# One batch ahead in a linear attention: an order of work changed on four engines, and blank rows written once instead of twice

## The chip, the cores and the metric

The program runs on one core of a Trainium2 chip. A core has five engines that each take their own list of instructions in order: TensorE (PE in the profile; its weight loads are listed as PEld), VectorE (DVE), ScalarE (ACT), GpSimd (POOL) and SyncE (SP), which here only issues DMAs. Between engines order is kept by semaphores: an instruction adds to one when it is done, and another engine waits for a count. The metric is the device time of one execution in microseconds (us). The kernel before took 1893.66 us, the median of three runs (1888.53 to 1898.19).

## The reference

The model is one layer chain on `x` of 16 batches, 256 tokens, 128 features, float32:

```
x = x + attn_a(layernorm(x))    # linear attention, 4 heads, 64 memory slots
x = x + ffn(layernorm(x))       # attention of 16 heads, then 8 experts, one per token
x = x + attn_b(layernorm(x))    # causal attention with a position bias
x = x + ffn(layernorm(x))       # the same weights again
```

What matters here is `attn_a`, and the experts in `ffn`. For each batch of `attn_a`:

```
q, k, v = silu(conv4(x @ Wq)), silu(conv4(x @ Wk)), silu(conv4(x @ Wv));  q, k = rope(q, k)
s = clip(x @ Ws, -32, 32);  E = exp(s);  Z = cumsum(E)      # what the scan over tokens comes to
ok = (q against all earlier k, weighted by E) / Z           # "reading of keys"
p  = softmax(ok) / Z
o  = (p against all earlier E, weighted by v)               # "reading of values"
o  = o * rsqrt(mean(o*o) + eps) * gnorm * silu(x @ Wg)      # the gate
x  = x + o @ Wo                                             # output projection, residual
```

For the experts every token goes to the one expert whose logit is largest. The kernel does not run all eight on every token: it sorts the tokens by expert into a table in DRAM, rounds each expert's part up to blocks of 128 rows, and runs 40 blocks.

## The kernel before

The five engines' programs are written by hand. Stage 1 is the linear attention (`gla_*`), from 24 to 502 us of the trace. Then come the attention of the first feed-forward layer (`attn_*`, run `f1`), its experts (`moe_*`, run 0), the attention with bias and the second feed-forward's attention (`b`, `f2`), and the experts again (run 1).

In stage 1 a step works on three batches at once: `a` is at its tail (gate, output projection, residual), `b` in its second half (reading keys and values), `c` in its first half (layer norm, projections, rotation, E, Z). `gla_steps` (line 247) writes out the first two and last two steps and loops over the rest, two steps in a pass. What each engine does in a step, and in what order, is the body of `step` in `gla_vector` (365), `gla_gpsimd` (403), `gla_scalar` (422) and `gla_tensor` (592). The functions that they call, by engine:

- DVE: `layer_norm` (statistics at 267, aggregates at 271, then a wait for POOL's `rstd`, then the normalised rows `g_xn` at 275), `residual` (363), `read_keys` (281 to 285, ending in what the exponential of the softmax reads), `clip` (290), `silu_gate` (305), `softmax` (295 to 301, ending in `g_pv`), `silu_qk` (310, 313), `mask_values` (336), `mask_keys` (328), `squares` (343 to 347), `sums` (332, a reciprocal of Z for the whole batch), `gate` (351 to 358).
- POOL: two instructions for the layer norm's `rstd` (407, 410), two for the gate's (414, 417).
- PE: `read_keys` (470, 483, 486), `turn_gated` (582), `turn_x` (503, the transposes of `g_xn`), `project_out` (588), `turn_keys` (495), `project` (511 for s and gate, 516 for q, k, v), `turn_p` (470 again, the transposes of `g_pv`), `sums` (530 to 532), `read_values` (463, 464), `rotate` (536), `turn_v` (541), `keys` (463, 464), `out` (558, 561), `turn_out` (568).
- ACT: copies out of PSUM and the exponentials; `g_xnT` is at 434, `g_oT` at 431, E at 448.

Three waits matter below. `project` waits for the reciprocal of the batch before (`G["rz"]`), since that frees the PSUM bank it writes. `turn_p` waits for the residual of batch `a` (`G["x"]`), since it writes the bank that the output projection filled. `residual` waits for `project_out` (`G["y"]`).

The sorted table is `row_sorted` in DRAM: per expert a region of CAP = 33 x 128 rows of 257 floats, and 128 rows of blanks behind the last. A blank row has the number of no token, so that what an expert makes of it is dropped on the way out. Each token's row is sent there by an indirect DMA of POOL (`dispatch`, 943), the last two when the last batch is routed. Before, the blank rows that fill up each expert's last block are written in each of the two expert stages: `route_vector` works out where each expert's rows end (`m_pad`, 1578, 1581), SP reads the eight numbers one by one and issues eight DMAs from the SBUF tile `blank` (1745), and waits for them (`padded`, 1748) before the first block is read back (1751).

Of the kernel before, what the change touches and what calls it, by code (L numbers as in the profile page):

```python
# [7 lines left out]
F32 = mybir.dt.float32  # L8
# [6 lines left out]
P = 128  # L15
# [28 lines left out]
ROUTE = 16  # L44
# [22 lines left out]
def build(nc, io):  # L67
    with ExitStack() as ctx:
# [76 lines left out]
        m_pad, m_pad_u = sb("m_pad", [P, NE]), sb("m_pad_u", [P, NE], U32)  # L145
# [23 lines left out]
        row_sorted = nc.dram_tensor("row_sorted", (NE * CAP + P, XW), F32, kind="Internal").ap()  # L169
# [52 lines left out]
        padded = ctx.enter_context(nc.semaphore("r_padded"))  # L222
# [24 lines left out]
        def gla_steps(eng, step):  # L247

            step(None, None, 0, 1)
            step(None, 0, 1, 0)  # L250
            with eng.Fori(0, B // 2 - 1) as i:
                for k in range(2):
                    step(i * 2 + k, i * 2 + (k + 1), i * 2 + (k + 2), 1 - k)
            step(B - 2, B - 1, None, 1)
            step(B - 1, None, None, 0)

        def gla_vector(dve):
# [6 lines left out]
            def layer_norm(c):  # L264
# [5 lines left out]
                for t in range(TB):  # L270
                    nc.vector.bn_aggr(g_mv[:, 2 * t:2 * t + 2], g_st[:, 6 * t:6 * t + 6]).then_inc(G["mv"].sem, 1)
                dve.wait_ge(G["rstd"].sem, G["rstd"].at(c, 1))
# [92 lines left out]
            def step(a, b, c, r):  # L365
# [3 lines left out]
                if first:  # L369
                    layer_norm(c)  # L370
                if tail:
                    residual(a)
                if second:
                    read_keys(b, r)
                if first:
                    clip(c)
                    silu_gate(c, q)
                if second:
                    softmax(b, r)
                if first:  # L380
                    silu_qk(c)
                if second:
# [19 lines left out]
        def gla_gpsimd(pool):  # L402
            def step(a, b, c, r):
                if c is not None:
                    pool.wait_ge(G["mv"].sem, G["mv"].at(c, TB))
                    pool.sem_inc(passed, 1)
                    nc.gpsimd.tensor_scalar(g_ve[:, :, None], v3(g_mv[:], TB, 1, 2), EPS, None, ALU.add).then_inc(G["ve"].sem, 1)
                    pool.wait_ge(G["ve"].sem, G["ve"].at(c, 1))
# [12 lines left out]
        def gla_scalar(act):  # L421
            def step(a, b, c, r):
                q, tail, second, first = 1 - r, a is not None, b is not None, c is not None
                if second:
# [3 lines left out]
                    nc.scalar.copy(g_sc[:], ps[4][:]).then_inc(G["okt"].sem, 1)  # L428
                if tail:
                    act.wait_ge(G["oT"].sem, G["oT"].at(a, 1))  # L430
                    nc.scalar.copy(g_oT[:], ps[7][:, 0:T]).then_inc(G["oTs"].sem, 1)
                if first:
                    act.wait_ge(G["xT"].sem, G["xT"].at(c, 1))
                    nc.scalar.copy(g_xnT[:, PAD:], ps[3][:, 0:T]).then_inc(G["xnT"].sem, 1)
# [26 lines left out]
        def gla_tensor(pe):  # L461
# [130 lines left out]
            def step(a, b, c, r):  # L592
# [1366 lines left out]
```

## Time and profile before

| what | us |
|---|---|
| median of 3 runs (lowest, highest) | 1893.66 (1888.53, 1898.19) |
| the profiled execution | 1885.99 |
| its span, first to last instruction | 1884.1 |
| PE, DVE, ACT, POOL busy over the span | 1478.3, 1125.5, 727.8, 578.4 |
| mean granted TensorE clock, as a share of full speed | 0.869 |

The profiled execution is 7.7 us below the median of the timed runs. Busy time is summed over all stages; no engine is busy throughout, and what a change in one stage is worth has to be read in that stage. In the rows below, a timeline row is: start in us, duration in us, engine, line of the kernel, operation, output tile, input tile, size, count, and in brackets how long the engine sat idle before it and what it then waited for. Rows of equal instructions that follow each other are merged, and the duration covers all of them. Some tiles share memory: `a_ks` and `a_qs` in stage 1 are second copies of `g_E`, `g_rz`, `g_v`, `g_sg` and `g_A`.

### The profile page before, as it was taken

How to read it: one execution, taken by the hardware profiler on the slowest of the kernel's cores; microseconds unless marked ns; L12 is line 12 of the kernel's file. 1: busy time of each engine (PE TensorE's matmuls, PEld its weight loads, DVE VectorE, ACT ScalarE, POOL GpSimd, SP SyncE). 2: the span in 40 equal slices, each digit the busy share in tenths (PEclk: the TensorE clock that was granted, in tenths of full speed). 3: DMA queues.
4: the chain of work that ended last, by engine and by line, in shares of the span. 5: the costliest groups of instructions: out<-in, count | busy, mean ns of one | idle time of the engine just before them, and what ended most of it. 6: DMA issues, size and time to landing. Idle time of an engine off the chain costs nothing.

```text
span 1884.1 us, 40497 instructions
## 1 busy us (share of the span) xinstructions
PE 1478.3 (78%) x12180; PEld 908.5 (48%) x12181; DVE 1125.5 (60%) x3020; ACT 727.8 (39%) x1508; POOL 578.4 (31%) x1059
## 2 busy tenths in 40 slices
PE   3778778778347888887597599999998888888498
PEld 2556555556224444443376255555544444444276
DVE  2667676666457877773243356555667777874243
ACT  0212212211116655564242044444446655556143
POOL 1010010110224555543144223222323555542144
PEclk9889888889559989997698589999989988999599
DMA  6000000000043343330223433333334343430221
GB/s 199 1 1 0 0 0 0 0 0 0 20 93 82 88 95 82 91 73 19 69 77 101 101 70 78 79 77 79 85 78 90 81 92 87 95 86 16 62 81 55
DMA packets 125180, 116.80 MB, mean 62 GB/s; under 512 B 17255, under 2 KB 107885, under 8 KB 125028
## 3 DMA queue, kind: packets, MB, share of 16 engines
q1 hardware_dynamic: 119396, 102.28, 23.5%
q0 software_dynamic: 5632, 12.63, 1.9%
q8 instruction: 78, 1.28, 0.3%
q14 instruction: 74, 0.61, 0.1%
HBM read 61.06 MB, written 53.65 MB: 61 GB/s over the span
## 4 chain that ended last, share of the span: by engine, by line
PE 45%; DVE 11%; issue 7%; POOL 3%; SPq 3%; DMA 3%; ACT 1%; DVEq 0%; POOLq 0%; ACTq 0%
PE ps L1329 5%; PE ps L1635 4%; PE ps L1649 4%; PE ps L1333 3%; PE ps L1273 3%; PE ps L1278 3%; PE ps L1349 3%; DVE g_e L748 2%; PE ps L1246 2%; PE ps L1640 2%; DVE a_nm L748 2%; PE ps L1363 2%; PE ps L1285 2%; PE ps L1280 1%; PE ps L1247 1%
## 5 line engine op out<-in xcount | busy, mean ns | idle before, releaser
L1153 ACT ACTIVATE a_P<-ps 128x512 f32<-128x512 f32 (+1 forms) x384 | 215.4, 565 | 262.7 <-PE ps L1300 142.3
L748 DVE TENSOR_REDUCE a_nm<-ps 128x2 f32<-128x512 f32 x256 | 168.8, 683 | 74.7 <-PE ps L1285 71.1
L752 DVE TENSOR_REDUCE g_e<-ps 128x3 f32<-128x384 f32 x256 | 138.3, 555 | 122.1 <-PE ps L1288 120.4
L748 DVE TENSOR_REDUCE g_e<-ps 128x2 f32<-128x512 f32 x256 | 168.6, 682 | 52.3 <-PE ps L1285 51.1
L1278 PE MATMUL ps<-a_ks,a_qs 54*128 54x256 bf16 x384 | 108.3, 297 | 74.0 <-DVE a_nm L748 36.3
L954 POOL TENSOR_SCALAR a_ve<-a_mv 128x2 f32<-128x2 f32 x112 | 24.6, 219 | 382.8 <-DVE a_mv L693 377.0
L1278 PEld LDWEIGHTS ps<-a_ks,a_qs 54*128 54x128 bf16 x384 | 35.7, 95 | 155.6 <-DVE a_nm L748 65.3
L414 POOL TENSOR_SCALAR g_sv<-g_ss 128x8 f32<-128x8 f32 x16 | 3.2, 197 | 345.6 <-DVE g_ss L347 345.6
L1293 PE MATMUL ps<-a_qs,a_ks 57*128 57x256 bf16 x384 | 107.1, 290 | 2.5 <-ACT a_P L1153 1.2
L1285 PE MATMUL ps<-a_ks,a_qs 54*128 54x256 bf16 x384 | 107.7, 296 | 0.0
L1300 PE MATMUL ps<-a_qs,a_ks 57*128 57x256 bf16 x384 | 105.1, 284 | 0.0
L943 POOL DMA_INDIRECT row_sorted<-a_row,a_pr x64 | 65.6, 1024 | 126.7 <-DVE a_pr L678 117.0
L1153 ACT ACTIVATE g_rt<-ps 128x512 f32<-128x512 f32 (+1 forms) x96 | 53.9, 561 | 117.7 <-PE ps L1300 73.0
L1273 PE MATMUL ps<-later_k,identb 128*128 128x256 bf16 x256 | 76.5, 301 | 20.7 <-DMA a_ks<-qk_parts 8.7
L1635 PE MATMUL ps<-m_w,g_o 128*128 x160 | 88.3, 635 | 1.6 <-issue 0.7
L957 POOL TENSOR_TENSOR a_rs<-a_ve,neg_half 128x2 f32<-128x2 f32 x112 | 82.3, 735 | 20.7 <-POOL a_ve L954 20.7
L516 PE MATMUL ps<-g_xnT,g_wc 128*128 128x256 f32 x384 | 88.4, 387 | 0.0
L516 PEld LDWEIGHTS ps<-g_xnT,g_wc 128*128 128x128 f32 x384 | 75.8, 197 | 16.9 <-issue 4.5
L1681 ACT ACTIVATE g_o<-ps,a_colsf 128x128 f32<-128x128 f32 x80 | 36.6, 457 | 114.7 <-PE ps L1627 114.7
L1273 PE MATMUL ps<-later_q,identb 128*128 128x256 bf16 x256 | 73.3, 286 | 7.8 <-DMA a_qs<-a_mT 4.5
L1158 ACT COPY g_A<-ps 128x512 f32<-128x512 f32 x96 | 56.0, 583 | 47.3 <-PE ps L1333 47.2
L1712 DVE COPY g_ek<-ps 128x512 f32<-128x512 f32 x40 | 27.7, 692 | 76.2 <-PE ps L1640 74.2
(324 smaller groups left out, 4738.0 us busy)
## 6 DMA issues: line engine op xcount, KB each, us to landing
qk_parts<-a_pt SPq DMA_DIRECT2D x192, 96.0 KB, 2.3
qk_parts<-a_pt SPq DMA_DIRECT2D x288, 64.0 KB, 2.1
a_qs<-qk_parts SPq DMA_DIRECT2D x72, 192.0 KB, 3.6
a_ks<-qk_parts SPq DMA_DIRECT2D x72, 192.0 KB, 4.2
g_A<-row_sorted SPq DMA_DIRECT2D x40, 128.5 KB
g_B<-row_sorted SPq DMA_DIRECT2D x40, 128.5 KB
g_wc<-qk_parts SPq DMA_DIRECT2D x24, 192.0 KB, 3.9
g_cw<-qk_parts SPq DMA_DIRECT2D x24, 192.0 KB, 4.4
```

The costliest lines, as they stand in the source:

```text
L516: ins = nc.tensor.matmul(out, g_wc[:, (n * KS + s) * P:(n * KS + s + 1) * P], g_xnT[:, s:s + T], start=(s == 0), stop=(s == KS - 1))
L748: nc.vector.tensor_reduce(a_nms[r % 2].rearrange("p (t h) -> p t h", t=TB)[:, :, slot(h)], ps[h % 2][:].rearrange("p (t c) -> p t c", t=TB ...
L752: nc.vector.tensor_reduce(a_m3s[r % 2][:, 3 * slot(h):3 * slot(h) + 3], ps[h % 2][:, 0:CAUSAL].rearrange("p (t c) -> p t c", c=P), AXX, AL ...
L957: nc.gpsimd.tensor_tensor(a_rs[li][:], a_ve[li][:], neg_half[:, 0:TB], ALU.pow).then_inc(S[f"rstd{li}"].sem, 1)
L1153: nc.scalar.activation(a_P[h % NP][:, 0:W], ps[2 + h % 2][:, 0:W], ACT.Exp).then_inc(S["PT"].sem, 1)
L1273: nc.tensor.matmul(out[:, P:CAUSAL], identb[:], later[:], start=True, stop=False)
L1278: nc.tensor.matmul(out[:, 0:T], q[:, 0:P], kk, start=True, stop=True)
L1285: nc.tensor.matmul(out[:, T:2 * T], q[:, P:T], kk, start=True, stop=True).then_inc(S["S"].sem, 1)
L1293: nc.tensor.matmul(out[:, 0:T], kk[:, 0:P], q, start=True, stop=True)
L1300: nc.tensor.matmul(out[:, T:2 * T], kk[:, P:T], q, start=True, stop=True).then_inc(S["ST"].sem, 1)
L1329: nc.tensor.matmul(bank[col:col + VA, c:c + T], va[:, 0, h, :], a_P[h % NP][:, 0:T], start=True, stop=not ffn)
L1635: nc.tensor.matmul(ps[r][:], m_zT[r], m_w1[:, bass.ds(e * HID, HID)], start=True, stop=True).then_inc(M["h"].sem, 1)
```

## The change

There are two parts.

In stage 1 a step now works on four batches. A new role `d` is one batch ahead of `c`: the layer norm of `d` (split into `statistics` and `normalise`) is done within the step before the one that projects it. On DVE `statistics(d)` stands ahead of the softmax and `normalise(d)` behind `silu_qk(c)`; `residual(a)` goes from ahead of `read_keys(b)` to behind the softmax. On PE `turn_x(c)` and `turn_keys(b)` go ahead of `turn_gated(a)`, and `project_out(a)` goes from ahead of `project(c)` to behind it. On ACT the copy of `g_xnT` goes ahead of that of `g_oT`. The first three and last four steps are written out, and the loop makes six passes instead of seven.

For the experts there are two tables, one for each run. SP fills both whole with blanks at the start of the program, 16 DMAs of 4224 rows and two of 128, and the eight small DMAs of each run, the numbers they needed and the wait for them go. POOL waits for all 18 fills before the first feed-forward's attention.

```diff
@@ gla_steps
-            step(None, None, 0, 1)
-            step(None, 0, 1, 0)
-            with eng.Fori(0, B // 2 - 1) as i:
+            step(None, None, None, 0, 0)
+            step(None, None, 0, 1, 1)
+            step(None, 0, 1, 2, 0)
+            with eng.Fori(0, B // 2 - 2) as i:
                 for k in range(2):
-                    step(i * 2 + k, i * 2 + (k + 1), i * 2 + (k + 2), 1 - k)
+                    step(i * 2 + k, i * 2 + (k + 1), i * 2 + (k + 2), i * 2 + (k + 3), 1 - k)
...
@@ gla_vector, step
                 if tail:
                     gate(a, q)
-                if first:
-                    layer_norm(c)
-                if tail:
-                    residual(a)
                 if second:
                     read_keys(b, r)
                 if first:
                     clip(c)
                     silu_gate(c, q)
+                if d is not None:
+                    statistics(d)
                 if second:
                     softmax(b, r)
+                if tail:
+                    residual(a)
                 if first:
                     silu_qk(c)
+                if d is not None:
+                    normalise(d)
...
@@ gla_tensor, step
                 if second:
                     read_keys(b, r)
+                if first:
+                    turn_x(c)
+                if second:
+                    turn_keys(b)
                 if tail:
                     turn_gated(a)
                 if first:
-                    turn_x(c)
+                    project(c)
                 if tail:
                     project_out(a)
-                if second:
-                    turn_keys(b)
-                if first:
-                    project(c)
                 if second:
                     turn_p(b)
...
@@ moe_sync
-            sp.wait_ge(MR["route"].sem, MR["route"].at(run, 3))
-            for e in range(NE):
-                first = sp.value_load(m_pad_u[0:1, e:e + 1], min_val=0, max_val=NE * CAP - P)
-                sp.dma_start(row_sorted[bass.ds(first, P), :], blank[:]).then_inc(padded, 16)
             sp.wait_ge(MR["route"].sem, MR["route"].at(run + 1, 0))
             sp.wait_ge(S["sent"].sem, S["sent"].at(RUN[f"f{run + 1}"] + B, 0))
-            sp.wait_ge(padded, 16 * NE * (run + 1))
...
@@ block.sync
-            sp.dma_start(row_sorted[NE * CAP:, :], blank[:]).then_inc(zeroed, 16)
+            for rows in row_sorted:
+                for e in range(NE):
+                    sp.dma_start(rows[e * CAP:(e + 1) * CAP, :].rearrange("(n p) c -> p n c", p=P),
+                                 blank[:, None, :].to_broadcast([P, CAP // P, XW])).then_inc(zeroed, 16)
+                sp.dma_start(rows[NE * CAP:, :], blank[:]).then_inc(zeroed, 16)
...
@@ block.gpsimd
-            pool.wait_ge(zeroed, 16)
+            pool.wait_ge(zeroed, 16 * 2 * (NE + 1))
```

PE in the second step of a loop pass, from the gated rows' transposes to those of `g_pv` (lines 582 to 470 before), with the PSUM banks as `ps` and a number. Before:

```order
L582 MATMUL ps7<-ident,g_o 128x128 x2
L500 ISA
L503 MATMUL ps3<-ident,g_xn 128x128 x2
L588 MATMUL ps7<-g_wo,g_oT 128x128 x2
L495 MATMUL ps5<-ident,g_sc 128x128 x4
L507 REGISTER_ALU
L508 ISA
L511 MATMUL ps1<-g_wsg,g_xnT 128x384
L511 MATMUL ps2<-g_wsg,g_xnT 128x384
L516 MATMUL ps0<-g_xnT,g_wc 128x256 x8
L516 MATMUL ps3<-g_xnT,g_wc 128x256 x4
L470 MATMUL ps7<-ident,g_pv 128x128 x4
```

The same place on PE now, where lines are some six higher:

```order
L506 ISA
L509 MATMUL ps3<-ident,g_xn 128x128 x2
L501 MATMUL ps5<-ident,g_sc 128x128 x4
L588 MATMUL ps7<-ident,g_o 128x128 x2
L513 REGISTER_ALU
L514 ISA
L517 MATMUL ps1<-g_wsg,g_xnT 128x384
L517 MATMUL ps2<-g_wsg,g_xnT 128x384
L522 MATMUL ps0<-g_xnT,g_wc 128x256 x8
L522 MATMUL ps3<-g_xnT,g_wc 128x256 x4
L594 MATMUL ps7<-g_wo,g_oT 128x128 x2
L476 MATMUL ps7<-ident,g_pv 128x128 x4
```

The transposes of `g_xn` and of the keys stand ahead of those of the gated rows, so that one matmul group alone is left between the gate and the projections; the output projection stands behind the projections, between them and the transposes of `g_pv`.

DVE in the first step of a loop pass, from the layer norm to the keys (267 to 283 before):

```order
L267 BN_STATS g_st<-x 128x6
L268 ISA
L271 BN_AGGR g_mv<-g_st 128x2 x2
L272 REGISTER_ALU
L275 TENSOR_SCALAR g_xn<-x,g_mv,g_rs 128x128 x2
L363 ISA
L363 TENSOR_TENSOR x<-x,ps7 128x256
L279 REGISTER_ALU
L281 TENSOR_TENSOR g_ok<-ps5,a_ks0 128x512
L283 TENSOR_REDUCE g_mx<-g_ok 128x8
```

DVE now, later in the same step, from the aggregates to the normalised rows:

```order
L272 BN_AGGR g_mv<-g_st 128x2 x2
L299 TENSOR_REDUCE g_sm<-g_ek 128x8
L301 RECIPROCAL g_sm<-g_sm 128x8
L303 TENSOR_TENSOR g_ek<-g_ek,g_sm 128x512
L305 TENSOR_TENSOR g_pv<-g_ek,a_ks0 128x512
L367 ISA
L367 TENSOR_TENSOR x<-x,ps7 128x256
L314 SCALAR_TENSOR_TENSOR g_qkv<-g_e,ps0 128x512
L316 REGISTER_ALU
L317 TENSOR_TENSOR g_qk<-g_qkv,cos 128x512
L276 REGISTER_ALU
L279 TENSOR_SCALAR g_xn<-x,g_mv,g_rs 128x128 x2
```

Four instructions of the softmax now lie between the aggregates and their use, and the residual is the first thing behind `g_pv`.

## Rows read from the trace of the kernel before

**Rows 1.** Windows: PE, PEld, DVE, ACT, POOL busy; PEclk, DMA share, GB/s.

```profile
22.00:26.00 4.00, 0.00 (x0) 0.00 (x0) 2.52 (x14) 0.00 (x0) 0.77 (x2) 1.00 1.04 369
30.00:34.00 4.00, 4.00 (x12) 2.60 (x12) 1.02 (x4) 0.45 (x2) 0.00 (x0) 1.00 1.05 289
60.00:500.00 440.00, 329.85 (x1876) 239.17 (x1876) 297.02 (x571) 83.97 (x194) 42.37 (x60) 0.86 0.00 0
908.00:916.50 8.50, 0.00 (x0) 0.00 (x0) 3.03 (x12) 0.00 (x0) 1.97 (x2) 0.50 0.41 139
```

**Rows 2.** Timeline of one step of stage 1, from the reciprocal to the projections.

```profile
244.15 3.35 DVE L332 RECIPROCAL a_ks<-ps 128x512 f32<-128x512 f32 x1
...
248.37 0.43 DVE L358 TENSOR_TENSOR g_o<-g_o,g_sg 128x256 f32<-128x256 f32 x1
248.71 0.48 DVE L267 BATCH_NORM_STATS2 g_st<-x 128x6 f32 x2
...
248.85 0.44 PE L582 MATMUL ps<-ident,g_o 128*128 128x128 f32 x2 [1.73 <-DVE g_o L358]
...
250.94 0.60 DVE L275 TENSOR_SCALAR g_xn<-x,g_mv,g_rs 128x128 f32 x2 [1.35 <-POOL g_rs L410]
...
251.59 0.69 PE L503 MATMUL ps<-ident,g_xn 128*128 128x128 f32 x2 [2.31 <-DVE g_xn L275]
...
252.07 1.06 PE L588 MATMUL ps<-g_wo,g_oT 128*128 128x128 f32 x4
...
253.28 0.42 DVE L363 TENSOR_TENSOR x<-x,ps 128x256 f32 x1 [1.75 <-PE ps L588]
...
253.78 1.74 PE L511 MATMUL ps<-g_wsg,g_xnT 128*128 128x384 f32 x4
```

**Rows 3.** Timeline, the same step from there to the next reciprocal.

```profile
255.36 5.35 PE L516 MATMUL ps<-g_xnT,g_wc 128*128 128x256 f32 x24
...
260.68 0.66 PE L470 MATMUL ps<-ident,g_pv 128*128 128x128 f32 x4
...
261.02 0.62 ACT L448 ACTIVATE g_E<-g_sc 128x512 f32<-128x512 f32 x1
...
261.79 0.67 PE L530 MATMUL ps<-g_E,tri 128*128 128x256 f32 x2 [0.45 <-ACT g_E L448]
...
264.20 1.02 DVE L336 TENSOR_TENSOR g_B<-ps,tri 128x384 f32<-128x384 f32 x2 [1.63 <-PE ps L464]
...
271.95 3.35 DVE L332 RECIPROCAL g_rz<-ps 128x512 f32<-128x512 f32 x1
```

**Rows 4.** Timeline, single rows of three other steps.

```profile
225.49 2.23 PE L511 MATMUL ps<-g_wsg,g_xnT 128*128 128x384 f32 x4
...
449.41 0.60 DVE L275 TENSOR_SCALAR g_xn<-x,g_mv,g_rs 128x128 f32 x2 [1.34 <-POOL g_rs L410]
...
452.26 2.76 PE L511 MATMUL ps<-g_wsg,g_xnT 128*128 128x384 f32 x4
...
471.87 3.35 DVE L332 RECIPROCAL a_ks<-ps 128x512 f32<-128x512 f32 x1
...
479.73 0.69 DVE L281 TENSOR_TENSOR g_ok<-ps,a_ks 128x512 f32<-128x512 f32 x1 [0.43 <-PE ps L495]
```

**Rows 5.** Timeline of the first expert stage's start: SP's and POOL's DMAs.

```profile
908.24 8.29 SPq L1745 DMA_DIRECT2D row_sorted<-blank  x8
909.47 0.97 POOL L943 DMA_INDIRECT row_sorted<-a_row,a_pr  x1 [0.31 <-issue]
919.78 3.68 SPq L1751 DMA_DIRECT2D g_A<-row_sorted  x4
```

**Rows 6.** SP's wait on the blanks (total, times, longest); landing of POOL's two DMAs.

```profile
SPq L1748 <- DMA row_sorted<-blank: 4.5, 2, 2.4
...
DMA to landing us min/median/max: 3.3/3.4/3.6
```

**Rows 7.** Timeline, SP at the start of the program.

```profile
21.42 9.70 SPq L1792 DMA_DIRECT2D row_sorted<-blank  x1
```

More of the change, by code:

```diff
@@ L43 @@
 MASKED = -1e30
-ROUTE = 16
+ROUTE = 14
 CAP = NT * P + P
@@ L167, in build @@
         loaded_experts = ctx.enter_context(nc.semaphore("loaded_experts"))
-        row_sorted = nc.dram_tensor("row_sorted", (NE * CAP + P, XW), F32, kind="Internal").ap()
+        row_sorted = [nc.dram_tensor(f"row_sorted{run}", (NE * CAP + P, XW), F32, kind="Internal").ap() for run in range(2)]
         x_between = nc.dram_tensor("x_between", (NT * P, D), F32, kind="Internal").ap()
@@ L262, in each, with statistics @@
                 return row[:, :, None].to_broadcast([P, TB * GH, n])
-            def layer_norm(c):
+            def statistics(c):
                 xt = [x[:, bass.ds(c * T + t * D, D)] for t in range(TB)]
@@ L271, in layer_norm, with normalise @@
                     nc.vector.bn_aggr(g_mv[:, 2 * t:2 * t + 2], g_st[:, 6 * t:6 * t + 6]).then_inc(G["mv"].sem, 1)
+            def normalise(c):
+                xt = [x[:, bass.ds(c * T + t * D, D)] for t in range(TB)]
                 dve.wait_ge(G["rstd"].sem, G["rstd"].at(c, 1))
@@ L421, in gla_scalar, with step @@
         def gla_scalar(act):
-            def step(a, b, c, r):
+            def step(a, b, c, d, r):
                 q, tail, second, first = 1 - r, a is not None, b is not None, c is not None
@@ L428, in step @@
                     nc.scalar.copy(g_sc[:], ps[4][:]).then_inc(G["okt"].sem, 1)
+                if first:
+                    act.wait_ge(G["xT"].sem, G["xT"].at(c, 1))
+                    nc.scalar.copy(g_xnT[:, PAD:], ps[3][:, 0:T]).then_inc(G["xnT"].sem, 1)
                 if tail:
@@ L590, in project_out, with step @@
                 ins.then_inc(G["y"].sem, 1)
-            def step(a, b, c, r):
+            def step(a, b, c, d, r):
                 q, tail, second, first = 1 - r, a is not None, b is not None, c is not None
@@ L595, in step @@
                     read_keys(b, r)
+                if first:
+                    turn_x(c)
+                if second:
+                    turn_keys(b)
                 if tail:
@@ L941, in dispatch @@
             pool.sem_inc(passed, 1)
+            rows = row_sorted[0 if S is A["f1"] else 1]
             for t in range(TB):
                 nc.gpsimd.indirect_dma_start(
-                    out=row_sorted, out_offset=bass.IndirectOffsetOnAxis(ap=a_pr[r][:, t:t + 1], axis=0),
+                    out=rows, out_offset=bass.IndirectOffsetOnAxis(ap=a_pr[r][:, t:t + 1], axis=0),
                     in_=a_row[r][:, t * XW:(t + 1) * XW], in_offset=None).then_inc(S["sent"].sem, 16)
@@ L1756, in moe_sync @@
                     sp.wait_ge(m_out[r % RY], out_count(p - RZ, r % RY))
-                    sp.dma_start(m_z[r], row_sorted[bass.ds(first, P), :]).then_inc(m_in[r], 16)
+                    sp.dma_start(m_z[r], row_sorted[run][bass.ds(first, P), :]).then_inc(m_in[r], 16)
         def outputs_done(sp, run):
```

48 lines of the change are left out of this document (21 added, 27 removed).

## The prediction

> **What bounds the kernel now.** I first read the table of windows, to see whether any engine or the DMA fills the stages that the change touches. From 60 to 500 us, nearly all of stage 1, PE is busy 329.85 of 440 us and DVE 297.02, the granted clock is 0.86 of full, and the DMA moves nothing [rows 1]. So no engine fills the stage; a chain of waits that runs through several engines sets its pace, and transfers put there meet no other transfers. Then I read the timeline of one step. The normalised rows come at 250.94 and seven steps later at 449.41 [rows 2, 4]: (449.41 - 250.94) / 7 = 28.35 us a step.
>
> The chain of that step is as follows [rows 2]. The reciprocal starts at 244.15 and holds DVE for 3.3 us. The gate's three products follow and end at 248.80. PE turns the gated rows (248.85, 0.44). DVE only now takes the statistics of the next batch (248.71), POOL makes its `rstd`, and the rows are normalised at 250.94, after 1.35 us of idle DVE. PE turns them at 251.59, having stood 2.31 us, then does the output projection, then the keys' transposes, and starts to project at 253.78. That is 9.63 us behind the reciprocal. The rest runs from the projections to the next reciprocal, 253.78 to 271.95 or 18.17 us [rows 2, 3]. In two other steps it is 225.49 to 244.15, or 18.66, and 452.26 to 471.87, or 19.61 [rows 2, 4]. It differs with the clock: the same four passes of L511 took 1.74, 2.23 and 2.76 us. The mean of the three is 18.8, and 9.6 + 18.8 = 28.4 agrees with the pace.
>
> The second place is the start of an expert stage, which I read in the timeline of SP and POOL. SP issues the eight blanks from 908.24 to 916.53, waits 2.4 us for the last to land, and issues the first read at 919.78 [rows 5, 6]. The tokens' rows were long there: POOL issued the last at 909.47, and it landed at most 3.6 us later [rows 5, 6].
>
> **The change, stage 1: what goes.** With the rows normalised a step early, the transposes of `g_xn` and of the keys lie beside the reciprocal, where PE stood idle for 1.73 us before the gated rows [rows 2]. What still has to come between reciprocal and projections is the gate (to 248.80) and one group of transposes (248.85 + 0.44 = 249.29). The other wait of `project`, for the reciprocal itself, is over at 247.5. So the projections start 5.14 us behind the reciprocal instead of 9.63: 4.49 us less.
>
> **What comes.** Behind the projections PE now has the output projection, then DVE the residual, and the transposes of `g_pv` wait for that, since they write its PSUM bank. Before, they began at 260.68, when the projections ended at 260.71 [rows 3]. The output projection took 1.06 us at 253 us [rows 2]. A stretch at half clock is my reading of that: the two transposes of `g_xn` just before it took 0.69, those of the gated rows 0.44 in a stretch before. At full clock half of it is 0.53. Then 0.15 from PE to DVE (252.07 + 1.06 = 253.13 to 253.28), 0.42 for the residual and 0.04 back: 1.14 us, or 1.7 at half clock. Part of it is covered. The next group on PE waits for E and began 0.45 us after the `g_pv` transposes ended (260.68 + 0.66 = 261.34 to 261.79, idle for ACT [rows 3]), and this gap closes. So 1.14 - 0.45 = 0.7 us stays on the path at full clock, 1.2 at half. I take 0.75. Queued behind the waiting transposes on PE are the sums, the reading of values and the rotation, and all move by it; on DVE `silu_qk` stands behind the residual and moves by about as much.
>
> The moved layer norm is still done in full. From the statistics to the normalised rows it took 2.23 us, 248.71 to 250.94, of which 0.48 are the statistics and 1.35 idle DVE waiting for POOL [rows 2]; so at most 0.9 us (2.23 - 1.35) now stand ahead of the softmax and push `g_pv`. But the keys' part of the softmax starts at once behind the gate, which is 0.5 us ahead of the projections instead of behind their start, and `g_pv` was ready when the projections ended. With the output projection and the residual still to come (1.14 us), it is no longer last. POOL's part has the softmax's four instructions to hide behind instead of the 1.35 us. The normalised rows stand in front of `mask_values`, before which DVE idles 1.63 us [rows 3], so 0.60 + 0.42 fits there; without this cover it would cost 0.6.
>
> **Sum for stage 1.** A step: 5.14 + 18.8 + 0.75 = 24.7 us instead of 28.35, which is 3.65 less. There are 15 changes from one batch to the next: 54.8 us. The last batch has nothing to project, but its keys are turned before the gated rows: its softmax can start right behind the gate, at 471.87 + 4.65 + 0.04 = 476.56, instead of 479.73 [rows 4]: 3.2 us. Together 58.0. With the remaining stretch at its shortest and longest, 18.17 and 19.61, and the added piece 0.7 to 1.2, a step is 24.0 to 25.95, and the stage gains 2.4 x 15 to 4.35 x 15, plus 3.2: 39 to 68 us.
>
> **The experts.** SP's first read then waits for the tokens' rows: 909.47 + 3.6 = 913.07. From the end of SP's old wait (916.53 + 2.4 = 918.93) to the read it took 0.85, so the read goes out at 913.92 instead of 919.78: 5.9 us. PE's first transposes wait for that read alone. There are two such stages with the same pattern: 11.8 us. At least it is 10 (a landing some 0.9 us later), at most 13 (a little over 3.3). The two removed DVE instructions are off the path.
>
> **The blanks.** 2 x (8 x 4224 + 128) rows of 1028 bytes are 69.7 MB. The trace has no transfer of this size. When the DMA was full it moved 369 and 289 GB/s; the eight blanks of an expert stage, of just such rows, went at 139 GB/s with 0.41 of the engines, or 339 when full [rows 1]. So they take 189 to 241 us; I take 206, by the nearest row. They begin when the expert weights are through, about 31 us (the small blank's issue at 21.42 was held for 9.70 [rows 7]), and end between 220 and 272 us. Who waits for them is POOL, behind its part of stage 1, and SP's next DMAs, which wait for the end of stage 1 anyway: now 502 us, then some 444. So the cover is about 170 us and they cost nothing. While the DMA was full from 30 to 34 us PE was busy all the time [rows 1], so I charge no slower engines either; bounds below under the rivals.
>
> By the Trainium skill ("DMA: Bandwidth & Descriptors", section "Queues, rings and completion order"), each DMA engine takes turns between the queue rows that have work, a packet at a time, and one row is the runtime's own, for refills among other things. By that rule code for the engines does not stand behind the blanks in SP's queue; it shares, and the sum stays.
>
> **All in all.** 58.0 + 11.8 = 69.8 us less than the profiled execution's 1885.99 gives 1816. The median of the runs lies 7.7 us higher, at 1893.66; the same gain from there is **1824 us**, my prediction.
>
> **Rivals.**
> (1) *The clock stays up.* With less idle PE in a step, the projections could run at full clock each time. L511's longest, 2.76 us, I read as all at half clock [rows 4], so at full it takes 1.38, and the shortest stretch, 18.17 with 1.74 of it L511, becomes 17.8. A step is 5.14 + 17.8 + 0.7 = 23.64: 4.71 x 15 + 3.2 + 11.8 = 85.7 us, 1808. For it: PE stood still for 1.7 and 2.3 us around the gated rows and only the first is left. Against it: the stretch between is now filled with short groups of transposes, and the clock also fell in other places of the step. The Trainium skill ("TensorE: Matmul & The Clock Gate", Part 1) has the full clock as what activity releases and idle time takes back, which speaks for it. Chance 0.13.
> (2) *A smaller gain.* The added wait for the residual lands at half clock, the stretch is as long as the longest seen, and code that the written-out steps need is held up behind the blanks. One issue was held 9.70 us behind a full queue [rows 7]; three such steps and the first loop pass would lose up to 39 us. Then 39 + 11.8 - 20 (half of that) = 31, 1863; without the loss of code 1843. For it: three steps are now written out while the DMA is full. Against: the rows at 30 us, where PE runs on. Chance 0.13 for above 1842 and still faster.
> (3) *The blanks are not done in time, and it is slower.* POOL and SP then start the first attention late, and each microsecond beyond 444 counts. It is slower than before once they end after 444 + 70 = 514 us, at under 69.7 MB / 483 us = 144 GB/s, 2.3 times slower than the nearest row; at 120 GB/s they end at 612 and the time is 1824 + 168 = 1992. For it: long runs of such writes to DRAM are not in the trace. Against: every row with a full DMA. Chance 0.04.
> (4) *The change does not do what it says in stage 1*: another wait keeps the projections where they are, say the residual's bank or the copy of `g_xnT`, which now stands behind the scores' copy on ACT. Then only 11.8 us are won, 1882. Against: that copy needs only transposes that now lie beside the reciprocal, and the residual of the step before is half a step old by then. Chance 0.03.
>
> **How the numbers follow.** The forecast has 0.67, with its own range of 1812 to 1842. The range that should hold the time 8 times in 10 takes in rival 1 and, by the spread of the runs before (5 us either way), reaches from 1804 to 1846. A measurement of this kernel tells half a per cent, some 9 us, from no change. Slower by more than that is rival 3, 0.04; within it, rival 4 in part and what lies between, 0.02; faster 0.94.
>
> **What would show it.** In the profile after: normalised rows every 24 to 25 us; the projections 5.1 us behind the reciprocal, held by the gated rows' transposes; PE's transposes of `g_pv` waiting for the residual instead of `g_pv`; no idle DVE before normalising; the DMA full from 31 to some 240 us and then empty; the first read of an expert stage 4.5 us behind the last dispatch's issue instead of 10.3. It is wrong if the DMA is still busy at 400 us, if steps last over 26 us, or if the attention stages, whose code is the same, take another time than before by more than a few microseconds.

## The result, and the profile after

The changed kernel takes 1807.34 us, the median of four runs (1798.07 to 1810.55). The kernel before, measured beside it, takes 1891.1 (1887.01 to 1898.19). The ratio is 0.9567, with a 95% interval of 0.9532 to 0.9602. The profiled execution took 1810.55 us with a span of 1808.7; it was 1885.99 and 1884.1 before.

Two pieces of the page after: busy time by engine, and the DMA in 40 slices of 45 us.

```profile
PE 1464.4 (81%) x12180; PEld 894.6 (49%) x12181; DVE 1120.0 (62%) x3016; ACT 729.2 (40%) x1508; POOL 578.5 (32%) x1059
...
DMA  9999990001433433301225333333334333330122
GB/s 280 293 290 285 296 287 17 0 1 29 88 87 88 98 81 88 88 16 41 80 72 122 73 83 84 75 79 81 87 80 88 84 85 83 86 87 14 43 84 56
```

The engines do about the same work as before (PE was busy 1478.3 us); the kernel got shorter because they wait less. The DMA is full for six slices, then empty until the first attention. The last fill landed at 277.5 us, and stage 1's last residual now starts at 431.4 instead of 502.2.

One fast step, in the timeline of the changed kernel; it answers to [rows 2, 3]:

```profile
214.44 3.35 DVE L336 RECIPROCAL a_ks<-ps 128x512 f32<-128x512 f32 x1
217.34 0.69 PE L509 MATMUL ps<-ident,g_xn 128*128 128x128 f32 x2
218.65 0.43 DVE L362 TENSOR_TENSOR g_o<-g_o,g_sg 128x256 f32<-128x256 f32 x1
219.14 0.44 PE L588 MATMUL ps<-ident,g_o 128*128 128x128 f32 x2 [0.39 <-DVE g_o L362]
219.43 1.53 PE L517 MATMUL ps<-g_wsg,g_xnT 128*128 128x384 f32 x4
220.79 5.35 PE L522 MATMUL ps<-g_xnT,g_wc 128*128 128x256 f32 x24
225.66 0.69 DVE L305 TENSOR_TENSOR g_pv<-g_ek,a_ks 128x512 f32<-128x512 f32 x1
225.98 0.61 PE L594 MATMUL ps<-g_wo,g_oT 128*128 128x128 f32 x4
226.73 0.42 DVE L367 TENSOR_TENSOR x<-x,ps 128x256 f32 x1 [0.37 <-PE ps L594]
227.30 0.63 PE L476 MATMUL ps<-ident,g_pv 128*128 128x128 f32 x4 [0.71 <-DVE x L367]
227.76 0.60 PE L536 MATMUL ps<-g_E,tri 128*128 128x256 f32 x2
228.39 0.60 DVE L279 TENSOR_SCALAR g_xn<-x,g_mv,g_rs 128x128 f32 x2
230.11 1.02 DVE L340 TENSOR_TENSOR g_B<-ps,tri 128x384 f32<-128x384 f32 x2 [1.12 <-PE ps L470]
237.85 3.35 DVE L336 RECIPROCAL g_rz<-ps 128x512 f32<-128x512 f32 x1
```

Read it against the old step in three pieces. From the reciprocal to the projections: 219.43 - 214.44 = 4.99 us, where it was 9.63. PE's idle time in front of the gated rows is 0.39 us, and the wait for the normalised rows is gone, since `g_xn` was made at the end of the step before (228.39 is the next one). From the projections to the sums: 8.33 us, where it was 8.01; here PE waits 0.71 us for the residual. From the sums to the next reciprocal: 10.09, as before (10.16). So this step is 23.41 us.

Not every step is like that. Windows of the changed kernel over three steps in a row (from reciprocal to reciprocal); the columns are those of [rows 1]:

```profile
214.44:237.85 23.41, 21.15 (x124) 15.04 (x124) 19.33 (x39) 5.70 (x14) 2.75 (x5) 0.93 1.10 294
237.85:261.26 23.41, 19.57 (x124) 14.27 (x124) 19.34 (x39) 5.60 (x14) 2.76 (x5) 1.00 1.08 286
261.26:286.20 24.94, 21.07 (x124) 15.12 (x124) 19.39 (x40) 5.77 (x14) 2.78 (x5) 0.93 0.54 143
```

The first and the third have the same granted clock, 0.93 on average, yet one lasts 23.41 us and the other 24.9 (its window ends 0.04 us behind the next reciprocal's start). What differs is where the slow clock lies. Two windows of the same trace:

```profile
214.44:217.34 2.90, 2.76 (x17) 1.68 (x17) 2.90 (x2) 0.20 (x1) 1.64 (x2) 0.52 1.11 290
266.45:269.10 2.65, 2.65 (x6) 1.42 (x6) 1.44 (x3) 1.00 (x2) 0.00 (x0) 0.50 1.08 300
```

In the first step TensorE runs mostly at 1.2 GHz (a granted clock of 0.52; 2.4 GHz is 1.00) while DVE does its reciprocal; PE is not waited for there, and the time costs nothing. In the third it falls to 1.2 GHz just as the projections begin. The four passes of L517 take 2.76 instead of 1.53 us, and they are on the path:

```profile
265.97 0.69 PE L588 MATMUL ps<-ident,g_o 128*128 128x128 f32 x2 [1.70 <-DVE g_o L362]
266.45 2.76 PE L517 MATMUL ps<-g_wsg,g_xnT 128*128 128x384 f32 x4
```

PE had stood 1.70 us before it. In the second step it had stood 1.63 us at the same place, and the projections ran at full clock (1.53 us): such a wait lets the clock fall, but not every time. Of the twelve steps from the fourth on, four are such long ones (24.87 to 25.02); the mean over the 15 changes of batch is 23.82, where it was 28.38.

The waits by line say the same. Before, PE waited 61.2 us in 16 times for the normalised rows (L503) and 45.3 in 16 for the gate (L582). After (us in total, times, longest):

```profile
PE ps L509 <- DVE g_xn L279: 27.0, 1, 27.0
PE ps L588 <- DVE g_o L362: 23.2, 16, 5.0
PE ps L476 <- DVE x L367: 13.2, 15, 3.4
```

Of the first wait only that of the very first batch is left, the second is halved, and the third is new: 61.2 + 45.3 - 27.0 - 23.2 - 13.2 = 43.1 us less. Stage 1 gained 70.8, so these waits are not all of it.

The first expert stage's start, which answers to [rows 5]:

```profile
840.22 0.97 POOL L950 DMA_INDIRECT row_sorted<-a_row,a_pr  x1 [0.30 <-issue]
844.02 3.77 SPq L1750 DMA_DIRECT2D g_A<-row_sorted  x4
```

The read goes out 3.80 us behind the last dispatch, in the second run 4.00; it was 10.31 and 9.92.

The span's 75.4 us of gain: stage 1 gives 70.8 (68.3 in the 15 steps, 3.0 in the last batch, less 0.55 at the start), the two reads 6.5 and 5.9. Against it the stretch between the first read and the second run's last dispatch is 7.4 us longer (855.0 against 847.6); of the pieces around it, that from stage 1 to the first dispatch is 1.5 us longer and that behind the second read 1.1 shorter. That stretch has the same code in both kernels.

### The profile page after: what moved, and what is told of

Read it like the earlier page. It is cut to its first block, busy times and chain, and to the rows that moved or that the text cites. A ratio compares the mean times of both kernels' runs of the same rounds, so it can differ in the third digit from the quotient of the medians.

```text
span 1808.7 us, 40341 instructions
## 1 busy us (share of the span) xinstructions
PE 1464.4 (81%) x12180; PEld 894.6 (49%) x12181; DVE 1120.0 (62%) x3016; ACT 729.2 (40%) x1508; POOL 578.5 (32%) x1059
## 4 chain that ended last, share of the span: by engine, by line
PE 47%; DVE 12%; issue 7%; DMA 3%; POOL 3%; SPq 3%; ACT 2%; DVEq 0%; POOLq 0%; ACTq 0%
PE ps L1336 5%; PE ps L1639 4%; PE ps L1653 4%; PE ps L1340 3%; PE ps L1280 3%; PE ps L1285 3%; PE ps L1356 3%; PE ps L1253 2%; DVE g_e L754 2%; PE ps L1644 2%; DVE a_nm L754 2%; PE ps L1370 2%; PE ps L1292 2%; PE ps L1287 1%; PE ps L1254 1%
## 5 line engine op out<-in xcount | busy, mean ns | idle before, releaser
L1336 PE MATMUL ps<-g_pv,a_va 128*32 128x256 f32 x192 | 70.4, 454 | 0.0
```

The costliest lines, as they stand in the source:

```text
L1336: nc.tensor.matmul(bank[col:col + VA, c:c + T], va[:, 0, h, :], a_P[h % NP][:, 0:T], start=True, stop=not ffn)
```

## The experiments

The theory at this point: in stage 1 the gain has two parts, a shorter chain and a slow clock that lies at another place; the blanks cost nothing because they end before stage 1 does; the rest is the earlier read. The rivals: the blanks slow stage 1 down and the order gains more than shown; or the order of one engine alone makes the gain.

**The order alone** (two parts of the change taken apart). The tables and blanks are those of before (the lines are against the changed kernel):

```diff
-        row_sorted = [nc.dram_tensor(f"row_sorted{run}", (NE * CAP + P, XW), F32, kind="Internal").ap() for run in range(2)]
+        row_sorted = nc.dram_tensor("row_sorted", (NE * CAP + P, XW), F32, kind="Internal").ap()
...
+            dve.wait_ge(done, at(1))
+            nc.vector.tensor_tensor(m_pad[:], m_cnt[:], region[:], ALU.add).then_inc(done, 1)
```

> The order of stage 1 alone is changed; the blanks are written as before. Theory (the two parts add, and the blanks neither slow nor speed stage 1): stage 1 ends 70.8 us earlier as in the changed kernel, its step is 23.8 us, and the expert stages' starts stay 10 us behind the dispatch: 1891 - 71 = 1820, or some 12 above the changed kernel. Rival A (the blanks in the DMA slow stage 1): the step is shorter than 23.8, 23.4 or less, and the time lies within 5 us of the changed kernel. Rival B (part of the gain comes from the tables): 1830 or more.

Measured: 1814.44 us, ratio 0.9593 [0.9554, 0.9632]. The step is 23.81 us, stage 1's last residual starts at 431.2, and the reads stand 10.26 and 10.36 us behind the dispatch. So the order alone makes stage 1's whole gain: its last residual started at 431.4 with the fills.

**The blanks alone**, with the order of before (again against the changed kernel):

```diff
-            step(None, None, None, 0, 0)
-            step(None, None, 0, 1, 1)
-            step(None, 0, 1, 2, 0)
-            with eng.Fori(0, B // 2 - 2) as i:
+            step(None, None, 0, 1)
+            step(None, 0, 1, 0)
+            with eng.Fori(0, B // 2 - 1) as i:
```

> The tables filled with blanks alone; stage 1 in its old order. Theory: the two expert stages start 6 us earlier each and nothing else changes, 1891 - 12 = 1879, with a step of 28.4 us while the DMA is full and after. Rival A (the blanks slow stage 1): the steps up to 274 us are longer than those behind it, and the time is 1885 or more. Rival B (the pads were hidden): 1891.

Measured: 1876.6 us, ratio 0.9915 [0.9874, 0.9956]. The reads stand 3.87 and 4.36 us behind the dispatch. Stage 1 ends at 502.1, a step is 28.31 us. Windows of this kernel, while the fills run and after them:

```profile
60.00:270.00 210.00, 163.08 (x924) 119.06 (x923) 144.52 (x280) 41.55 (x96) 19.39 (x28) 0.89 1.09 270
310.00:480.00 170.00, 132.60 (x752) 96.34 (x750) 117.29 (x224) 33.60 (x78) 15.68 (x22) 0.88 0.00 0
```

924 matmuls in 210 us and 752 in 170 us are both 4.4 a microsecond: a full DMA does not slow stage 1. Nor did loading of code stand behind the fills: six packets of the instruction queues landed between 40 and 270 us with the changed kernel as with the one before. The Trainium skill ("DMA: Bandwidth & Descriptors", section "Queues, rings and completion order") has each DMA engine take turns between the queue rows that have work, refills having a row of their own; that these six packets got through while SP's queue was full agrees. The two parts add up: stage 1's 71 us in the one and some 12 us of reads in the other are what both have together (by the times 4.1% and 0.85%, against 4.3%, which the intervals allow).

**Layer norm ahead, the old order on PE and ACT.** DVE and POOL as changed:

```diff
                 if second:
                     read_keys(b, r)
+                if tail:
+                    turn_gated(a)
                 if first:
                     turn_x(c)
+                if tail:
+                    project_out(a)
                 if second:
                     turn_keys(b)
-                if tail:
-                    turn_gated(a)
                 if first:
                     project(c)
-                if tail:
-                    project_out(a)
```

> The changed kernel, but PE and the two copies on ACT in the old order: the layer norm is a batch ahead, while the gated rows are turned first, then the normalised rows, then the output projection and the keys. Theory (what counts is what stands between the end of the gate and the projections): behind the gated rows' transposes come 0.5 to 0.7 for the normalised rows, 0.5 to 1.1 for the output projection, 0.6 to 1.1 for the keys, so the projections start some 7 us behind the reciprocal instead of 5.0, but the transposes of g_pv no longer wait for the residual (0.7 back): a step of 25 to 26 us, and 1807 + 15 x 1.5 = 1830. Rival (the layer norm's own chain was all there was to win): 1807. Rival (the order of PE did all): 1870.

Measured: 1853.75 us, ratio 0.9805 [0.9761, 0.985]; a step is 26.66 on average, where I had expected 25 to 26 and 1830 us. The timeline of one of its steps:

```profile
178.97 3.35 DVE L336 RECIPROCAL a_ks<-ps 128x512 f32<-128x512 f32 x1
...
183.67 0.69 PE L588 MATMUL ps<-ident,g_o 128*128 128x128 f32 x2 [3.04 <-DVE g_o L362]
...
186.69 2.77 PE L517 MATMUL ps<-g_wsg,g_xnT 128*128 128x384 f32 x4
```

PE stands 3.04 us for the gate in one piece, and the projections, 7.72 us behind the reciprocal, then run at the slow clock throughout (2.73 to 2.77 us for L517) in 11 of 15 steps; my sum had not counted that. So the layer norm ahead gives 28.38 - 26.66 = 1.7 us a step, and the order on PE and ACT the other 2.8, each with the clock that goes with it.

**The output projection ahead of the projections**, all else as changed. It gives the residual early, at the price of a later start:

```diff
-                if first:
-                    project(c)
                 if tail:
                     project_out(a)
+                if first:
+                    project(c)
```

> The changed kernel, but PE does the output projection ahead of the projections again (behind the gated rows' transposes). Theory (the wait for the residual costs 0.7 us a step, and the output projection would cost more ahead): the projections start behind the copy of the gated rows (0.4) and the output projection (0.6), at 6.0 us behind the reciprocal instead of 5.0, and 0.7 comes back behind them, so a step is 0.3 us longer and the time 1807 + 5 = 1812. Rival (the residual's wait is hidden by the wait for E): 1807 + 15 = 1822. Rival (it is the larger cost): 1800 or less.

Measured: 1823.69 us, ratio 0.9688 [0.9634, 0.9741]; a step is 24.85, 1.03 more than with the change. A long one of its steps in the timeline:

```profile
199.32 0.60 PE L588 MATMUL ps<-ident,g_o 128*128 128x128 f32 x2 [1.63 <-DVE g_o L362]
200.38 1.23 PE L594 MATMUL ps<-g_wo,g_oT 128*128 128x128 f32 x4 [0.46 <-ACT g_oT L440]
201.40 2.19 PE L517 MATMUL ps<-g_wsg,g_xnT 128*128 128x384 f32 x4
```

Its fast steps are 24.03, 0.62 more than 23.41: the projections start at 6.14, 1.15 later, and 0.53 comes back since no group waits for the residual. The other 0.4 is the clock, as nine of the 15 steps are long (25.3 to 25.7). Here PE stands 0.46 us for `g_oT` and then works at 1.2 GHz (1.23 us for the output projection, 0.61 at full clock) with the whole chain behind it. I had counted the first part only, and too low; the rival's number came close, but by another mechanism than it gave.

**Four tables instead of two**, so that the fills take twice as long:

```diff
-        row_sorted = [... for run in range(2)]
+        row_sorted = [... for run in range(4)]
...
-            pool.wait_ge(zeroed, 16 * 2 * (NE + 1))
+            pool.wait_ge(zeroed, 16 * 4 * (NE + 1))
```

> Four tables are filled instead of two, and POOL waits for all; the two further ones are never read. Theory (the fills cost nothing as long as they end ahead of stage 1, and all that is beyond counts): 139.5 MB at the 287 GB/s of the changed kernel end at 31 + 486 = 517 us, stage 1 ends at 431, so the first attention starts some 85 us late: 1890. Rival (a full DMA costs its share in other ways as well, or the wait is not on the path): 1807, or clearly over 1900.

Measured: 1923.78 us, ratio 1.0174 [1.0121, 1.0228]. POOL in its timeline, and a window of it:

```profile
554.48 0.22 POOL L961 TENSOR_SCALAR a_ve<-a_mv 128x2 f32<-128x2 f32 x1 [127.63 <-DMA row_sorted<-blank]
```

```profile
440.00:550.00 110.00, 0.00 (x0) 0.00 (x0) 0.00 (x0) 0.00 (x0) 0.00 (x0) 0.50 1.08 270
```

Stage 1 is untouched (a step of 23.82), and then PE, DVE, ACT and POOL stand still until the fills end at 553.7. From the end of stage 1 to the last dispatch it takes 531.0 instead of 408.8 us: what lies beyond stage 1's end counts in full. My figure had been 1890; the rate was 268 GB/s, not the 286 of the changed kernel's two tables, and that is the difference.

**Blind matmuls in front of the gated rows**, in the changed kernel. Three products that nothing reads fill PE's idle time:

```diff
+                if tail and first:
+                    filler(3)
                 if tail:
                     turn_gated(a)
```

> The changed kernel with three matmuls of 256 columns on PE between the keys' transposes and those of the gated rows, where PE stands still; their result is used by nothing. Theory (the steps of 24.9 us instead of 23.4 are those in which the clock is at half behind the gate, because PE had been idle): the idle is filled, the clock does not fall there, all steps are 23.4, and the time is 1807 - 7 = 1800; where the clock is at half the three take 2.6 us and cost up to 1 us. Rival (the clock falls for what happens elsewhere in the step): steps as before or longer by up to 1 us, 1807 to 1820.

Measured: 1809.99 us, ratio 0.9631 [0.9594, 0.9669] (the kernel before took 1880.33 beside it). The long steps are gone: steps are 23.42 or some 24.05. In its timeline a step of the second kind:

```profile
217.06 1.46 PE L588 MATMUL ps<-tri,ident 128*128 128x256 f32 x6
...
217.13 0.43 DVE L362 TENSOR_TENSOR g_o<-g_o,g_sg 128x256 f32<-128x256 f32 x1
...
218.35 0.38 PE L593 MATMUL ps<-ident,g_o 128*128 128x128 f32 x2
218.57 1.46 PE L517 MATMUL ps<-g_wsg,g_xnT 128*128 128x384 f32 x4
```

The projections run at full clock every time (1.46 to 1.53 for L517). So the idle time before the gate is what lets the clock fall upon them. But where PE ran at 1.2 GHz under the reciprocal it comes late to the fillers, and the gated rows, ready at 217.56, are turned at 218.35. The 0.7 us that this costs takes the gain back: a step is 23.68 on average, and the time no shorter, where I had expected 1800.

**The same in the kernel before**, to see how much of the old step was clock. Three blind products before the gated rows and four behind:

```diff
+                if tail and first:
+                    filler(3)
                 if tail:
                     turn_gated(a)
+                if tail and first:
+                    filler(4, ps[6])
```

> The kernel before, with three matmuls of 256 columns on PE ahead of the gated rows' transposes and four behind them, where PE stood still for 1.7 and 2.3 us; nothing uses their result. Theory (a part of what the change won is the clock, which fell twice in each step of the kernel before and no longer does): the half-clock stretches at the projections go, the step falls from 28.4 to some 27, and the time from 1891 to 1870. Rival (the clock has no part in it; the fill only adds work to PE): 1891 or up to 10 more.

Measured: 1859.65 us, ratio 0.9887 [0.9848, 0.9925]. Window of one step, and its projections in the timeline:

```profile
180.80:207.34 26.54, 22.89 (x138) 16.63 (x138) 19.54 (x40) 5.63 (x14) 2.77 (x5) 1.00 0.00 0
```

```profile
189.40 1.50 PE L511 MATMUL ps<-g_wsg,g_xnT 128*128 128x384 f32 x4
```

The clock stays at 2.4 GHz and every step is 26.5 us, with nothing moved; the fillers delay nothing, as the transposes of `g_xn` start 7.44 us behind the reciprocal in this step and in that of [rows 2]. This separates the two parts of the gain: at full clock the chain went from 26.49 to 23.41, 3.08 us a step; the slow clock cost 28.38 - 26.49 = 1.89 a step before and 23.82 - 23.41 = 0.41 now, 1.48 less. The Trainium skill ("TensorE: Matmul & The Clock Gate", Part 1) has full clock as what activity releases and idle time takes back; the granted clock of 0.99 over 60 to 430 us here, with 0.88 before, agrees.

**A version past the change: the reciprocal in two halves.** The gate needs DVE, and DVE is held 3.35 us by a reciprocal of which it needs nothing. The second half goes behind the gate, the statistics behind the residual, and the second block of the projections that wait for the bank behind the first product:

```diff
-                    sums(c, q)
+                    sums(c, q, 0)
...
                     gate(a, q)
                 if second:
+                    sums(b, r, 1)
                     read_keys(b, r)
...
-                if d is not None:
-                    statistics(d)
                 if second:
                     softmax(b, r)
                 if tail:
                     residual(a)
+                if d is not None:
+                    statistics(d)
```

> The changed kernel with the reciprocal in two halves, the gate between them; PE projects the first 128 tokens' s and gate and then q before the second 128 tokens, which alone wait for the second half; on DVE the statistics go behind the residual. Theory (what holds the projections now is the reciprocal of 3.3 us and the gate behind it): the gate ends at 3.3 us behind the reciprocal's start instead of 4.65, so the projections start about 1.2 us earlier, of which 0.4 to 1 is kept since the softmax starts 0.3 later: a step of 23.0, and 1807 - 12 = 1795. Rival (the softmax's chain on DVE takes over at once): 1807 or more.

> The split reciprocal once more, beside the changed kernel. Theory (a step of 22.6 instead of 23.8 and nothing else): 18 us less than the changed kernel in the same call, a ratio near 0.946. Rival (its gain was the chip's scatter): the same ratio as the changed kernel.

Measured: 1791.71 us, ratio 0.9521 [0.9484, 0.9559]; measured again 1787.13, ratio 0.945 [0.9417, 0.9482]. The changed kernel beside the second:

> The changed kernel once more, on the chip on which the split reciprocal is timed. Theory (what its timed runs gained over the gain of its profiled execution is scatter of the two long attention stages, whose code is the same): stage 1 again 15 steps of 23.8 us, the two reads 3.8 and 4.0 us behind their dispatches, and a ratio between 0.953 and 0.960. Rival (the change slows or speeds the stages behind it): the time from the first expert read to the second dispatch stays 7 us longer than the 847.6 of the kernel before.

It took 1807.1 us, ratio 0.9561 [0.9533, 0.959]. The two intervals don't touch: the split is 20 us faster than the change, and the fastest here. A step of it:

```profile
205.44 1.75 DVE L337 RECIPROCAL a_ks<-ps 128x256 f32<-128x256 f32 x1
...
208.66 1.75 DVE L337 RECIPROCAL a_ks<-ps 128x256 f32<-128x256 f32 x1
209.07 0.82 PE L519 MATMUL ps<-g_wsg,g_xnT 128*128 128x384 f32 x2
...
216.36 0.69 DVE L305 TENSOR_TENSOR g_pv<-g_ek,a_ks 128x512 f32<-128x512 f32 x1
216.97 0.42 DVE L369 TENSOR_TENSOR x<-x,ps 128x256 f32 x1
217.53 0.63 PE L479 MATMUL ps<-ident,g_pv 128*128 128x128 f32 x4 [1.37 <-DVE x L369]
```

The projections start 3.63 us behind the reciprocal instead of 4.99, and a step is 22.69 on average. But the residual now comes right behind `g_pv`, with no idle time, and PE waits 1.37 us for it instead of 0.71: DVE's softmax has become last. Is it the statistics' place that matters then?

**The split with the statistics where the change put them:**

```diff
+                if d is not None:
+                    statistics(d)
                 if second:
                     softmax(b, r)
...
-                if d is not None:
-                    statistics(d)
```

> The split reciprocal, but the statistics of the batch ahead stay in front of the softmax, as in the changed kernel. Theory (with the projections started earlier the softmax's chain on DVE is last, and the 0.9 us of statistics and aggregates in front of it are paid in full): the transposes of g_pv come 0.8 us later, a step of 23.4, 11 us more than with the statistics behind. Rival (the split alone is the gain, the statistics are hidden): a step of 22.6.

Measured: 1807.16 us, ratio 0.9568 [0.9529, 0.9606], no better than the changed kernel. The projections start as early (3.54), but `g_pv` ends 12.36 us behind the reciprocal instead of 11.6, the residual stands behind it, and the step is 23.74 on average, 1.05 longer; I had expected 0.8. A step of 23.4 us:

```profile
199.64 0.69 DVE L305 TENSOR_TENSOR g_pv<-g_ek,g_rz 128x512 f32<-128x512 f32 x1
200.25 0.41 DVE L369 TENSOR_TENSOR x<-x,ps 128x256 f32 x1
200.81 0.63 PE L479 MATMUL ps<-ident,g_pv 128*128 128x128 f32 x4 [2.21 <-DVE x L369]
```

PE waits 2.21 us there. Eleven of the 15 steps are at most 23.42 us, where the split has 22.65. The other four are 25.0 to 25.1, though the projections run at full clock in them too. There the clock falls behind PE's wait for the residual, which is as long in the other steps, and the next groups, which are on the path, take about 1.1 us each instead of 0.63 and 0.60:

```profile
128.98 1.09 PE L479 MATMUL ps<-ident,g_pv 128*128 128x128 f32 x4 [2.13 <-DVE x L369]
129.86 1.06 PE L541 MATMUL ps<-g_E,tri 128*128 128x256 f32 x2
```

In the change, the residual waits for the output projection and 0.8 us of statistics ahead of the softmax are free; once the projections start earlier, they are not.

## Why the prediction was right, and where it was not

The direction, the shorter chain and the earlier read were right; the number, 1824, lay 17 us too high. The range, 1804 to 1846, held only because it took in rival 1: the time lies outside the forecast's own 1812 to 1842 and at rival 1's 1808, to which I gave 0.13. Of the 17 us, 13.5 are the 15 steps (68.3 us gained instead of 54.8), and 2.6 lie in the kernel before, which took 1891.1 beside this one and not 1893.66. By steps:

- **Projections 5.14 us behind the reciprocal instead of 9.63.** Right: 4.99, and 5.18 in long steps.
- **The remaining stretch of 18.8 us, taken unchanged.** This is the step that failed. It was the mean of three stretches of before, and so held the clock of before. Measured without the added piece it is 17.88 in fast steps (23.41 - 4.99 - 0.54) and 19.2 in long ones, one in three: 18.3 on average, which is 0.5 of the 0.9 us by which the step was missed (the added piece is 0.2, the start of the projections 0.1). Rival 1 had 17.8 for every step. I had put against it that the clock fell in other places too. It does still fall, in the first of the three steps shown as far as in the third, but there under the reciprocal, where PE has slack. So rival 1's number was close while its mechanism, full clock on the projections each time, held in two steps of three. The forecast never asked where the slow clock would lie.
- **The added piece of 0.75.** Right in its parts, a little large in sum: 1.14 us from the end of the projections to the transposes of `g_pv`, measured 1.16, behind the residual as said. Net it is 0.54: the sums begin 1.62 us behind the end of the projections, where it was 1.08.
- **The step of 24.7, 54.8 us for 15.** Measured 23.82 and 68.3. With the bounds of the sum, 24.0 to 25.95, it fell below the lowest; stage 1 as a whole gained 70.8, where the bounds said 39 to 68.
- **The last batch, 3.2 us.** Measured 3.0.
- **The moved layer norm costs nothing.** Right for this kernel: `g_pv` ends before the residual starts, 226.35 and 226.73, and `g_xn` is made in front of an idle time that is still 1.12 us. The cover is thin, as the last experiment shows.
- **The experts, 2 x 5.9 us.** Measured 6.5 and 5.9; the reads stand 3.8 and 4.0 us behind the dispatch, 4.5 was forecast. The bound of "at most 13" is 12.4 by the 3.3 us that it names, and 12.4 was measured.
- **The blanks in 189 to 241 us, done at 220 to 272.** Too fast, if by little: 244 us at 286 GB/s, done at 277.5; the blanks alone took until 294 at 268 GB/s. The rate of the short burst, 339 [rows 1], did not hold for long fills. That they cost nothing was right, with a cover of 154 us where I had 170. SP's own wait shows it (waits of the changed kernel; how long SP waited for the end of stage 1):

```profile
SPq L1496 <- DVE x L367: 160.9, 1, 160.9
```

- **The attention stages unchanged within a few microseconds**, as a sign. It was a poor one: the stretch between the two expert stages was 7.4 us longer in the profile after, but with the same kernel profiled again 2.2, and it lay between 842 and 860 us over all these kernels, whose code is the same there. It scatters, and I read no effect of the change from it. It goes with TensorE's clock: for the same 6906 matmuls PE was busy 719 to 723 us in the five kernels in which the stretch took 842 to 847 us at a granted clock of 0.89, 731 in the profile after (855.0 us, 0.88) and 740 in the first run of the split (860.5, 0.86), while DVE was busy 498 to 499 us in all of them. Why the clock falls more in one execution than in another is open.

Of the rivals, the third's rule (each microsecond beyond stage 1's end counts) was shown with four tables; two tables are far from it. The second's loss by held code did not show. The fourth is out, since the order alone gives the 71 us.

## What to carry to other kernels

When a chain crosses several engines, price the stretch that stays at the clock it will have, not at the mean of before: see where the idle time will lie and whether that engine is waited for behind it. In the long steps here the slow clock came right behind PE's idle time: 1.70 us before the projections in the change, 2.13 before the transposes of `g_pv` in the last experiment. With the idle time before the gate filled, the projections kept full clock in every step. A wait that goes lets the next-latest chain through, and work that was free in front of it (here 0.8 us of statistics) then costs its full time; look for it before the next change, not after. Transfers in a stage with an empty DMA were free here up to the end of that stage and cost in full beyond it (the four tables' fills ended 123 us behind it, and the first expert stage came 122 us later), so the sum that matters is bytes by a pessimistic rate against that end.

## What the runs showed of the hardware that I had not expected

- The same mean clock of 0.93 over a step cost nothing in one step and 1.5 us in another.
- Seven blind matmuls a step, which compute nothing, made the old kernel 1.1% faster.
- The rate of long fills from one SBUF tile into DRAM in packets of 1028 bytes went with the chip and not with the kernel. In windows from 34 to 270 us, with the DMA full throughout, three kernels on one chip had 272 to 273 GB/s (the blanks alone, the layer norm ahead, four tables), three on a second 290 to 292 (the output projection first, the fillers in the changed kernel, the split) and three on a third 296 (the changed kernel again, the split again, the split with the statistics in front). The first run of the changed kernel had 291. What differs between the chips is open.
- A big DMA holds its issuer: SP at the start of the changed kernel, first and last row of the fills:

```profile
21.36 113.65 SPq L1793 DMA_DIRECT2D row_sorted<-blank  x8
...
255.82 15.15 SPq L1795 DMA_DIRECT2D row_sorted<-blank  x1
```

Eight issues kept SP for 113.65 us, and nothing behind the fills in SP's list could have gone out before 271 us. Here nothing had to.
